# Half of the shared expert moved behind the routed tiles of a mixture-of-experts layer

## The diff under test

The shared expert keeps only slots 0 to 7 in its old place (16 up blocks, 8 down blocks). Slots 8 to 15 become 16 extra items behind the 79 tiles, two for each slot (one for each half of the shared width): their rows are read plainly, the shared weights are loaded as tiles 79 and 80, and their results go from PSUM into the accumulator. The final gathers are issued beside these items, into 16 buffers instead of 12, and the additions are woven between the items from the seventh on, three per item. In the front, 4 instead of 12 up blocks stand between the norms; the table of weight rows is built before the sort, and weight loads are issued ahead of the row gathers; the sort's one-hots are four deep, with a down block before every fourth slot.

```diff
+NFS = 8
+NSH = NSLOT - NFS
...
-        NG = 12
+        NG = 16
+        NIT = NTILE + 2 * NSH
+        NX = NTILE + NSH
...
+        def w_of(i):
+            return i if i < NTILE else NTILE + (i - NTILE) % 2
+        def x_of(i):
+            return i if i < NTILE else NTILE + (i - NTILE) // 2
...
-        NHB = 32
-        EARLY = 12
+        NHB = 2 * NFS
+        EARLY = 4
...
             for m in range(NSLOT):
                 s.wait_ge(c_add, TOPK * m + TOPK)
+                s.wait_ge(z_ev, 2 * m + 2)
                 s.dma_start(out_d[m], acc(m)).then_inc(o_out[m % 4], 16)
...
             for n in range(TOPK * NSLOT):
                 m, k = n // TOPK, n % TOPK
+                if n in (6, 12, 18):
+                    rows(NTILE + 5 + (n - 6) // 6)
                 w.wait_ge(c_add, n - NG + 1)
                 w.wait_ge(g_in[n % NG], 16 * (n // NG))
...
+            def combine(upto):
+                nonlocal c_done
+                while c_done < min(upto, TOPK * NSLOT):
+                    n = c_done
+                    m, k = n // TOPK, n % TOPK
+                    w.wait_ge(g_in[n % NG], 16 * (n // NG + 1))
+                    w.wait_ge(z_ev, 2 * NFS if m < NFS else 2 * m + 2)
+                    w.wait_ge(c_add, n)
+                    v.scalar_tensor_tensor(acc(m), gbuf(n), CK[:, k * NSLOT + m:k * NSLOT + m + 1], acc(m),
+                                           ALU.mult, ALU.add).then_inc(c_add, 1)
+                    c_done += 1
...
-            for i in range(NTILE + 1):
+            for i in range(NIT + 1):
...
+                elif i > NTILE and (i - NTILE) % 2 == 0:
+                    zadd(NFS + (i - NTILE) // 2 - 1)
+                if i >= NTILE + 7:
+                    combine(3 * (i - NTILE - 6))
+            combine(TOPK * NSLOT)
...
-            for k in range(EARLY, 16):
+            for k in range(EARLY, 10):
                 shared_up(k)
-            shared_down(0)
-            shared_down(1)
             ranks()
-            shared_down(2)
-            for m in range(4):
+            for k in range(10, NHB):
+                shared_up(k)
+            for m in range(NSLOT):
+                if m % 4 == 0:
+                    shared_down(m // 4)
                 sort(m)
-            shared_down(3)
...
-            for tt in range(8, NSLOT):
+            for tt in range(4, NFS):
                 shared_down(tt)
...
+            def z_down(i):
+                s, half = (i - NTILE) // 2, (i - NTILE) % 2
+                b = w_of(i)
+                w.wait_ge(as_ev, i + 1 - NTILE)
+                w.wait_ge(w2_in[b % 4], 16 * (b // 4 + 1))
+                for h in range(2):
+                    if half == 0:
+                        w.wait_ge(y_ev1 if h else y_ev0, NTILE)
+                        w.wait_ge(z_ev, 2 * (NFS + s - 1) + h + 1)
+                    for c in range(4):
+                        lo = 8192 + c * 1024 + h * 512
+                        ins = t.matmul(YP[:, h * 512:(h + 1) * 512], two(AT, i, 512)[:, c * 128:(c + 1) * 128],
+                                       WB[b % 4][:, lo: lo + 512], start=(half == 0 and c == 0),
+                                       stop=(half == 1 and c == 3))
+                    if half == 1:
+                        ins.then_inc(z_mm, 1)
+                    elif h == 1:
+                        ins.then_inc(as_mm, 1)
```

More of the change, by code:

```diff
@@ L635, in build_program @@
         XRL = WB1[:, 0:3 * D]
-        HOTB, HOTJ, TOKV = XRL[:, 0:1024], XRL[:, 1024:1024 + 8 * NTILE], XRL[:, 1664:1664 + 16 * NTILE]
+        HOTB, HOTJ, TOKV = WB1[:, 0:2048], WB1[:, 2048:2048 + 16 * NTILE], WB1[:, 3328:3328 + 32 * NTILE]
         GWF, POSF = SCR[:, D:D + 128], SCR[:, D:D + TOPK * NSLOT]
@@ L696, in ys, with four, last_item @@
             return YSB[(i // 2) % 2][:, (i % 2) * D:(i % 2) * D + D]
+        def four(buf, m, n):
+            return buf[:, (m % 4) * n:(m % 4) * n + n]
         def gbuf(n):
             b = n % NG
-            return WBS[b // 6][:, (b % 6) * 2 * D:(b % 6 + 1) * 2 * D].bitcast(F32)
+            if b < 12:
+                return WB[1 + b // 6][:, (b % 6) * 2 * D:(b % 6 + 1) * 2 * D].bitcast(F32)
+            return YSB[(b - 12) // 2][:, (b % 2) * D:(b % 2) * D + D]
+        def w_of(i):
+            return i if i < NTILE else NTILE + (i - NTILE) % 2
+        def x_of(i):
+            return i if i < NTILE else NTILE + (i - NTILE) // 2
+        def last_item(q):
+            return q if q < NTILE else NTILE + 2 * (q - NTILE) + 1
         gw_in, tab_in, sw_in = sem("gw_in"), sem("tab_in"), [sem("sw_in0"), sem("sw_in1")]
@@ L718, in build_program @@
         y_mm, y_ev0, y_ev1 = sem("y_mm"), sem("y_ev0"), sem("y_ev1")
+        xs_ev, as_ev, as_mm, z_mm = sem("xs_ev"), sem("as_ev"), sem("as_mm"), sem("z_mm")
         y_out = [sem(f"y_out{i}") for i in range(4)]
@@ L764, in rows @@
                     w.wait_ge(x_in[i % 4], 16 * (i // 4))
+                if i >= NTILE:
+                    m = NFS + i - NTILE
+                    g.dma_start(xin(i), xn_d[m * 128:(m + 1) * 128, :]).then_inc(x_in[i % 4], 16)
+                    return
                 j = tile_of(i)
@@ L774, in weights @@
                 elif i == 1:
-                    w.wait_ge(sort_mm, NSLOT)
+                    if name == "w13":
+                        w.wait_ge(sort_mm, NSLOT)
                 elif i < 4:
-                    w.wait_ge(s_h3, NHB) if name == "w13" else w.wait_ge(s_y, 2 * NSLOT)
+                    w.wait_ge(s_h3, NHB) if name == "w13" else w.wait_ge(s_y, 2 * NFS)
                 elif name == "w13":
@@ L783, in weights @@
                     w.wait_ge(w2_in[i % 4], 16 * (i // 4))
+                if i >= NTILE:
+                    rows_of = slice((NEXP + i - NTILE) * 128, (NEXP + i - NTILE + 1) * 128)
+                    if name == "w13":
+                        g.dma_start(WB[i % 4][:, 0:8192], wb13[rows_of, :]).then_inc(w13_in[i % 4], 16)
+                    else:
+                        g.dma_start(WB[i % 4][:, 8192:WCOL], wb2[rows_of, :]).then_inc(w2_in[i % 4], 16)
+                    return
                 j = tile_of(i)
@@ L791, in weights @@
                                          bounds_check=last, oob_is_err=False).then_inc(w2_in[i % 4], 16)
+            weights(0, "w13")
+            weights(0, "w2")
+            weights(2, "w13")
             for i in range(4):
@@ L796, in ffn_gpsimd @@
             weights(1, "w2")
-            weights(0, "w13")
-            weights(0, "w2")
-            weights(2, "w13")
             weights(3, "w13")
@@ L803, in ffn_gpsimd @@
             for i in range(NTILE):
-                if i + 4 < NTILE:
-                    rows(i + 4)
+                rows(i + 4)
+                if i + 4 < NTILE + 2:
                     weights(i + 4, "w13")
-                if 4 <= i + 3 < NTILE:
+                if 4 <= i + 3 < NTILE + 2:
                     weights(i + 3, "w2")
+            rows(NTILE + 4)
             for q in range(4):
@@ L851, in mul @@
                              H3[k % 2][:, :]).then_inc(s_mul, 1)
+            c_done = 0
             def zadd(tt):
                 for h in range(2):
-                    w.wait_ge(s_y, 2 * tt + h + 1)
+                    if tt < NFS:
+                        w.wait_ge(s_y, 2 * tt + h + 1)
+                    else:
+                        w.wait_ge(z_mm, 2 * (tt - NFS) + h + 1)
                     v.tensor_add(acc(tt)[:, h * 512:(h + 1) * 512], acc(tt)[:, h * 512:(h + 1) * 512],
@@ L885, in ffn_vector @@
             step(v.reduce_max(GMAX[:, :], b3(GSC[:, :], 4), axis=AX.X))
-            mul(EARLY)
+            mul(4)
             mine = spread(GMAX[:, 0:1], (4, NSLOT), (1, 4), (0, 4))
@@ L897, in ffn_vector @@
             step(v.tensor_tensor(b3(MS[:, :], 4), b3(GSC[:, :], 4), _bcast(GSEL[:, :], 4), ALU.mult))
-            mul(EARLY + 1)
+            mul(5)
             for m in range(NSLOT):
@@ L901, in ffn_vector @@
             step(i)
-            mul(EARLY + 2)
+            mul(6)
             for m in range(NSLOT):
@@ L907, in ffn_vector @@
             step(v.tensor_copy(IDXF, IDX8))
-            mul(EARLY + 3)
-            zadd(0)
+            mul(7)
             for k in range(TOPK):
@@ L914, in ffn_vector @@
             step(i)
+            mul(8)
             step(v.reduce_sum(SELF[:, :], ONEHOT[:, :].rearrange("p (k x) -> p x k", k=TOPK), axis=AX.X))
             v.tensor_copy(SELB[:, :], SELF[:, :]).then_inc(r_sel, 1)
-            zadd(1)
+            mul(9)
             w.wait_ge(r_rank, 1)
@@ L925, in ffn_vector @@
             step(v.tensor_tensor(END, START, TE, ALU.add))
+            mul(10)
+            wrow, wsame = WIXF[:, 0:NTILE], WIXF[:, NTILE:2 * NTILE]
+            step(v.tensor_tensor(b3(PROD[:, 0:16 * NTILE], 16), spread(END, (0, NTILE), (1, 16)),
+                                 spread(tab("i128"), (1, NTILE), (0, 16)), ALU.is_le))
+            step(v.reduce_sum(EI, b3(PROD[:, 0:16 * NTILE], 16), axis=AX.X))
```

(107 more changed lines are left out.)

## What the kernel has to compute

```python
# x: (2, 8192, 1024); each core owns 2048 rows = 16 slots of 128
def ffn(x, gate_w, w1, w2, w3, ws1, ws2, ws3):
    weights, indices = gate(x, gate_w)     # softmax of 16, best 2 of 4 groups, then top 4 experts
    c = zeros((T, 16)).at[arange(T)[:, None], indices].add(weights)
    h1 = einsum('td,edi->tei', x, w1)      # 16 experts, 1024 -> 512
    h3 = einsum('td,edi->tei', x, w3)
    y = einsum('tei,eid,te->td', silu(h1) * h3, w2, c)
    z = silu(x @ ws1) * (x @ ws3) @ ws2    # shared expert, 1024 -> 1024 -> 1024
    return y + z
# x = x + ffn(layernorm(x), ...)
```

## The kernel as it stood

| | before |
|---|---|
| time, median of 3 runs | 1757.84 us (1748.49 to 1763.76) |
| the profiled execution: time, span of its slowest core | 1766.89 us, 1765.3 us |
| TensorE matmul busy | 1345.7 us (76%) |
| VectorE, ScalarE, GpSimd busy | 784.3, 543.0, 390.1 us |
| TensorE busy in 920 to 1000 us (norms) | 77.88 of 80 us |
| VectorE: first one-hot of the sort | 1019.70 us |
| first matmul of the first expert tile | 1167.41 us |
| end of the last expert matmul in the chain of waits | 1632.58 us |
| HBM read and written | 481.71 and 110.62 MB |

### Its profile

One profiled execution on the slowest core, in us unless ns is written; L12 is line 12 of the kernel. 1 busy time (PEld: TensorE's weight loads), 2 busy tenths in 40 slices (PEclk: granted clock), 3 DMA queues, 4 the chain that ended last, 5 costly groups with the idle time before them and its releaser, 6 DMA issues.

```text
span 1765.3 us, 23894 instructions; the slowest of 8 cores (1695.8 to 1765.3 us)
## 1 busy us (share of the span) xinstructions
PE 1345.7 (76%) x7724; PEld 662.9 (38%) x7724; DVE 784.3 (44%) x1386; ACT 543.0 (31%) x918; POOL 390.1 (22%) x438
## 2 busy tenths in 40 slices
PE   0657994999979867785529958999999999999000
PEld 0223442444434333342226423445555555554000
DVE  1334442555626444454325643234444344443567
ACT  2444441544526334445237321102222122212000
POOL 0000000101001000000001001024554455542774
PEclk9878996999989888987859968999999999999555
DMA  9898999998998999976388202158595947864898
GB/s 188 165 182 164 144 122 95 135 158 139 142 134 160 142 115 148 142 151 150 78 210 150 49 0 96 60 203 284 177 365 187 310 135 242 246 221 170 287 328 348
DMA packets 169832, 305.44 MB, mean 173 GB/s; under 512 B 110256, under 2 KB 110768, under 8 KB 164336
## 3 DMA queue, kind: packets, MB, share of 16 engines
q0 software_dynamic: 56720, 180.35, 46.4%
q1 hardware_dynamic: 112992, 123.58, 32.3%
HBM read 481.71 MB, written 110.62 MB: 336 GB/s over the span
## 4 chain that ended last, share of the span: by engine, by line
PE 36%; DMA 6%; issue 3%; DVE 2%; POOL 2%; ACT 1%; another core or an unknown queue 0%; DVEq 0%; SPq 0%; ACTq 0%; POOLq 0%
PE H L1240 15%; PE YP L1253 8%; PE H L1138 6%; DMA WBS<-ys_d,POSI 3%; PE YP L1151 3%; DMA xn_d<-WB 2%; PE XTP L1218 2%; POOL WBS L816 2%; PE ATP L1227 1%; ACT WB L1071 1%; DVE ACC L1024 0%; PE YP L1121 0%; PE LOP L1108 0%; DVE WB L947 0%; ACT WB L1072 0%
## 5 line engine op out<-in xcount | busy, mean ns | idle before, releaser
L561 PE MATMUL PS_PV<-VP,PTS 128*128 128x512 bf16 x1088 | 252.5, 385 | 0.0
L332 POOL DMA_DIRECT2D wb<-w_img x108 | 59.0, 547 | 726.3 <-PE PS_SE L540 316.2
L1012 DVE TENSOR_TENSOR SCR<-SIL,H 128x512 bf16<-128x512 f32 x79 | 54.3, 688 | 241.1 <-PE H L1240 122.3
L540 PE MATMUL PS_SO<-KP,Q 128*128 128x512 bf16 x664 | 154.0, 386 | 0.0
L561 PEld LDWEIGHTS PS_PV<-VP,PTS 128*128 128x128 bf16 x1088 | 105.3, 99 | 116.0 <-issue 7.8
L1240 PE MATMUL H<-WBS,SCR 128*128 128x512 bf16 x624 | 141.0, 379 | 0.1
L519 PE MATMUL PS_PV<-KP,VP 128*128 128x512 bf16 x256 | 69.4, 437 | 79.8 <-DMA KP<-VP 57.6
L1138 PE MATMUL H<-XF,WBS 128*128 128x512 bf16 x512 | 123.8, 402 | 1.9 <-DVE APRS L850 1.9
L389 DVE SCALAR_TENSOR_TENSOR ACC<-ACC,SM,PS_PV 128x1024 f32<-128x1024 f32 x56 | 71.6, 1279 | 81.8 <-PE PS_PV L561 81.4
L343 DVE BATCH_NORM_STATS2 SM<-STG 128x6 f32<-128x512 f32 x80 | 55.1, 689 | 115.3 <-DMA STG<-x_seq 69.3
L540 PE MATMUL PS_SE<-KP,Q 128*128 128x512 bf16 x424 | 105.6, 404 | 0.0
(11 more groups left out here) (174 smaller groups left out, 2016.2 us busy)
## 6 DMA issues: line engine op xcount, KB each, us to landing
wb<-w_img POOLq DMA_DIRECT2D x108, 512.0 KB, 11.6
STG<-x_seq SPq DMA_DIRECT2D x64, 512.0 KB, 9.5
ys_d<-APRS SPq DMA_DIRECT2D x40, 512.0 KB
ys_d<-XF SPq DMA_DIRECT2D x39, 512.0 KB
STG<-x_own SPq DMA_DIRECT2D x16, 512.0 KB, 5.8
XOWNF<-x_own POOLq DMA_DIRECT2D x16, 512.0 KB, 7.8
out<-ACC SPq DMA_DIRECT2D x16, 512.0 KB, 8.9
WBS<-wb SPq DMA_DIRECT2D x2, 2048.0 KB, 21.2
```

Of the source, the lines that this page charges most:

```text
L332: g.dma_start(dst, src).then_inc(cv_done, 16)
L540: ins = t.matmul(S[:, bank * 512:(bank + 1) * 512], qsl(dch, m * 128, 128), kslice(p % 2, dch, bank * 512, 512), start=(dch == 0 and bank ...
L561: ins = t.matmul(PS_PV[:, half * 512:(half + 1) * 512], PTS[:, lo: lo + 128], vslice(p % 2, kt, half * 512, 512), start=(kt == 0), stop=(k ...
```

## Expected

The prediction took TensorE and the routing chain by turns to bound the front, TensorE the tiles, and DMA the last 133 us. It summed 1758 - 99 (earlier first tile) + 15 (longer tail) = 1674 us, range 1645 to 1712.

## Measured

The edit saved 3.8% of the run time.

The changed kernel takes 1688.17 us (median of four executions, 1676.89 to 1691.20); beside it the kernel before took 1757.84 us. The ratio is 0.9618, 95% interval 0.9526 to 0.9709. Some executions of these kernels are slower by some per cent, many of them with a lower granted clock on half of the cores; all times here are medians of the others, and of the kernel with the conversions moved (last experiment) that leaves only one, 1739.45 us.

The account below looks back on a forecast made before the run.

Parts of the forecast that it names:

- The main mechanism: Front, before the first expert tile: the change takes 83 us of TensorE work off it.
- The first tile 99 us earlier: Front: the first expert tile starts at an estimated 1068 us instead of 1167 us, 99 us gained.
- fewer fillers: Sort: one-hots four deep and less filler work shorten it from 60 us to an estimated 34 to 40 us.
- The early weight table: Front: the weight table no longer stands before the last up blocks; no separate size given.
- Up to the first tile TensorE and the routing chain alternate: Front: before the first expert tile, TensorE and the routing chain on VectorE bound the kernel by turns.
- their 28 us: Front: eight shared-expert up blocks of 3.45 us cost 28 us more at least, counted as taken off.
- The tail 15 us longer: After the last tile: the stretch grows to about 148 us, 15 us lost.
- for about 10 us: Tail: additions start only after seven items, so sixteen buffers fill and transfers stop about 10 us.
- 34 additions in 44 us: Tail, about 97 us in: 34 additions of 1.28 us are left, 44 us, then the stores.
- the way of ending slower: Tail: TensorE at half clock, items 11.4 us, tail 111 us longer, 1770 us; chance of a slower kernel 0.02.

Follow-up runs that it names:

- last experiment: The changed kernel with the last 16 of the 108 weight conversions issued during the attention instead of between the norms; 1739.45 us.

## Review

### Why the prediction was nearly right

The forecast was 1674 us, the time 1688.17 us. The main mechanism held; the size of one term, the tail, was off, and one statement about what bounds the front was wrong.

**The main cause, shown.** The kernel became 70 us faster because half of the shared expert, 83 us of matmuls, left the way to the first expert tile, where TensorE ran it without a gap and no tile could start, for the tail, where TensorE had stood idle behind DMA. With that undone (the shared expert of all slots in front, the first loads ordered as before, all else as changed) the kernel took 1742.9 us, 55 us more: 102.1 us instead of 16.6 from the token list to the first tile, and a tail of 130.7 us instead of 155.4. The rest of the change, without the move, brought 14 us against the kernel before (9 to 31 by the interval).

**The first tile 99 us earlier: right.** From the first norm to the first tile the medians add up to 284.4 us before and 187.5 us after, 97 us. The parts were not as forecast. The sort went from 53.1 to 21.4 us, 32 us less, where 60 to 34 or 40 was forecast, 20 to 26 less; with the one-hots two deep it took 32.5 us, so 11 us are the depth's, and before the change VectorE waited 23.1 us in the sort for three up blocks. The forecast spoke of fewer fillers; there are four blocks in the sort as before, but VectorE no longer waits for them. From the token list to the first tile 76 us went, where the forecast took 83 us of matmuls off the front, three of the moved blocks standing in the sort. The early weight table was forecast to stop standing before the up blocks; put back behind the sort it cost 10 us before the first tile and 5 in the tiles, 1701.6 us in all. The routing took 11 us back. That these parts add up so closely to 99 is partly luck.

**"Up to the first tile TensorE and the routing chain alternate": wrong for the norms.** TensorE was busy for 77.88 of 80 us there, which looked like a bound. That window leaves out the first 40 us of the stage on the same core, and its last 13 us are routing already. Kernel before, core 1 (length, busy time of TensorE, its weight loads, VectorE, ScalarE, GpSimd, then clock, DMA share, GB/s):

```profile
880.00:920.00 40.00, 7.24 (x96) 6.25 (x96) 5.95 (x9) 11.44 (x11) 2.61 (x5) 0.50 0.99 228
920.00:1000.00 80.00, 77.88 (x797) 46.61 (x798) 42.62 (x97) 51.22 (x57) 8.82 (x11) 0.94 0.65 118
```

In those 40 us TensorE worked 7.24 us at half clock, the DMA share was 0.99, and VectorE once waited 30.5 us for the stores of normed rows. Behind that TensorE did set the pace, but the stores were close behind it as the next limit. The norm stage took 106.6 us with twelve up blocks, 106.2 with four, and 106.7 when the twelve were put back; in four other kernels with four blocks it took 96.3 to 103.9 us. So taking away eight blocks of 3.45 us gave 0 to 10 of their 28 us. On core 0 the DMA share over the stage was 0.93 before and 0.97 after:

```profile
856.00:954.00 98.00, 73.50 (x827) 47.96 (x840) 40.21 (x62) 56.88 (x61) 11.79 (x16) 0.79 0.93 190
```

```profile
874.00:982.00 108.00, 54.42 (x708) 41.56 (x709) 34.89 (x53) 52.67 (x53) 9.64 (x16) 0.58 0.97 170
```

```profile
DVE WB L836 <- DMA xn_d<-WB: 21.3, 2, 19.4
```

```profile
DVE WB L874 <- DMA xn_d<-WB: 54.3, 9, 31.1
```

The first two lines are that stage before and after, in the same columns, the last two what VectorE waited there for the stores of normed rows (total us, times, longest). TensorE lost 19 us of work, and VectorE's wait for the stores grew from 21.3 to 54.3 us: the time turned into another wait. With the sixteen weight conversions out of the stage it took 71.7 us, so the conversions hold the stores up. The Trainium skill, on the page "DMA: Bandwidth & Descriptors", section "Issuing engines are not separate DMA queues", says that transfers issued by different engines end up on the same 16 DMA engines and interleave. The trace agrees: stores issued by SyncE took 15.4 us to land beside conversions issued by GpSimd, and 2.0 us without them. So the eight blocks that were taken from between the norms gave little there and made the routing longer, 43.3 instead of 34.8 us.

**The tail 15 us longer: the step that was too small.** It became 23 us longer, 155.4 instead of 132.5 us. The forecast named the first reason, too small: additions that start only after seven items let the sixteen buffers fill, and the gathers stop "for about 10 us". On core 0 the longest stop was 12.2 us, on cores 4 to 7 it was 20 to 24 us, and all waits of the gathers for additions add up to 31 us (median of the cores). With the additions started four items earlier those waits fell to 15 us and the tail to 142.6 us.

The second reason the forecast put at nothing: the work of the DMA engines grew. The whole tail of core 6 before, after, and with the additions started earlier (columns as in the windows above):

```profile
1599.60:1734.60 135.00, 0.00 (x0) 0.00 (x0) 82.26 (x64) 0.58 (x1) 83.88 (x64) 0.51 0.93 311
1489.90:1646.10 156.20, 88.78 (x489) 42.62 (x485) 101.92 (x96) 25.91 (x39) 71.78 (x67) 0.81 0.83 277
1464.40:1604.10 139.70, 86.42 (x488) 42.35 (x485) 101.69 (x95) 25.89 (x39) 74.75 (x67) 0.82 0.92 309
```

Length times DMA share is the time in which the DMA engines were busy, the rest their idle time. The medians of the eight cores, in this order: idle 9.5, 24.4 and 9.8 us; busy 123.5, 132.2 and 130.2 us; moved 42.0, 44.2 and 44.4 MB. So the stop makes up 13 to 15 of the 23 us in these profiles, and it went with the earlier additions; the other 7 to 9 us are DMA work that the sum left out. Rows for the extra items are among it (three loads of 256 KB in the tail of core 0); how much each load costs was not tried. Behind the last item the forecast had 34 additions in 44 us; the 37 that were left took 57 to 66 us, on core 0 with VectorE waiting for gathers between them.

On cores 0 to 3 sixteen items took 87 to 89 us, 5.6 us each on core 0, as forecast (5.7). On cores 4 to 7 they took 98 to 114 us, and the first addition starts later there, 48 to 55 us after the tiles. On core 4 VectorE, ScalarE and GpSimd stand still around the third item and go on within 0.6 us of one another:

```profile
1541.73 0.69 DVE L1056 TENSOR_TENSOR SCR<-SIL,H 128x512 bf16<-128x512 f32 x1 [16.38 <-remote]
1541.79 1.01 ACT L1124 COPY SCR<-XTP 128x1024 bf16<-128x1024 bf16 x1 [7.88 <-remote]
```

What released them the trace does not tell; the cause stays open. On core 0 TensorE kept a granted clock of 1.00 among the items, and the way of ending slower, items of 11.4 us at half clock, did not come about.

**The rest.** The tiles took 3 us more; that is a fifth of the miss of 14 us and was not followed up.

### What to carry to other kernels

Work that stands on the path before a stage bound by one engine can be worth moving behind it, into a stretch where that engine idles behind DMA: here 83 us moved cost 23 us there. When such a stretch is a stream of transfers through buffers, start the consumer that frees the buffers early: four items earlier brought the idle time of the DMA engines from 24 back to 10 us. Count what the moved work itself loads, too: 2 MB more came with 7 to 9 us more of DMA time. And an engine that is 97% busy in a window can have another limit right behind it: taking 28 us of its work away gave 0 to 10 us, and the window had left out 33 us of idle time in the same stage.

### What was not expected of the hardware

Sixteen conversions of 512 KB left the norm stage 35 us shorter but, issued in the attention, let that end 79 us later (918 instead of 839 us on cores 4 to 7). The conversions are spread over the whole attention, and there was little room: the DMA share over the first 800 us was 0.91 to 0.96 in the changed kernel, and 0.97 to 1.00 on cores 4 to 7 with the conversions added. Why they cost more there than they gave back, and which transfers they held up, was not tried.
